# Attention blocks 4 to 7 emitted between the tiles of the projection stage, and x loaded in f32 and cast on ScalarE

## The chip, the cores and the metric

The kernel runs on the 8 cores of one Trainium2 chip. Each core does the same work on 1024 of the 8192 tokens, with all weights, and no core talks to another. The metric is the device time of the slowest core in microseconds (us). Engines: PE is the matmul engine (TensorE), ACT is ScalarE, DVE is VectorE, POOL is GpSimd, SP is the sync engine, which here only issues DMAs.

## The reference

Shapes: inputs (4, 2048, 4096) in f32, inner width 1024, 16 heads of 64, attention inside blocks of 128 tokens.

```python
x = conv_general_dilated(inputs, conv_w (3, 4096, 3072), padding='SAME') + conv_b
q, k, v = split(x, 3); reshape to blocks of 128 tokens
qh = q @ wq + bq; kh = k @ wk + bk; vh = v @ wv + bv          # 16 heads of 64
p = softmax(where(causal, (qh / 8) @ kh^T, -1e9))             # per block and head
o = (p @ vh) @ wo + bo
y = layernorm(inputs + o @ proj_w + proj_b)
out = layernorm(y + y @ W^T + b + ((y @ A^T) * probs) @ B)    # 16 experts of rank 16
```

## The kernel before

Everything is kept transposed: channels on the 128 partitions, tokens along the free dimension. A small scheduler (`Sched`) appends each instruction to the list of its engine, in the order in which the Python code emits it, with the semaphore values that it waits for. Each engine runs its list strictly in that order, so the order of emission is the order of the work. DVE, ACT and POOL instructions also wait for the one before them on their own engine. The semaphores tC, vC, cC and gC count the work of PE, DVE, ACT and POOL.

The stages, with the lines of the profile:

1. Convolution as matmuls (L325), then q and k (L382) and v (L415). Weights come in by POOL DMAs that cast f32 to bf16.
2. A first pass over the scores of the 8 blocks of 128 tokens (L456), each followed by a maximum over the block on DVE (L465, 128x2048). The even blocks use PSUM tensor psA, the odd ones psB, each of 4 banks. A short chain (L469 to L495) then turns the maxima into one negative offset per block, on all partitions (`gneg`).
3. Attention proper. For each block: 16 score matmuls (`attn_smm`, L508); then `attn_chain`: exp on ACT (L522, writes `pb`), causal mask on POOL (L526), four matmuls with a matrix of ones for the row sums (L532), reciprocal on DVE (L538, 128x2048 f32), normalisation on POOL (L541), 16 output matmuls (L550), four copies on ACT into `otb` (L566). The emission is smm(0), smm(1), chain(0), smm(2), chain(1) and so on, so on ACT the exp of block b+1 stands behind the four copies of block b.
4. `emit_p4(half)` for 512 tokens: 8 output tiles with wo (8 matmuls each, L624, evacuated by ACT at L634), then 32 tiles with projw. Such a tile is 8 matmuls (L703), one more that adds x by the identity matrix (L710, reads `xjit`), an evacuation on ACT with the bias (L719, writes `res1`), and three tiles later the statistics of the layer norm: a square on ACT (L734, writes `sqtmp`) and two matmuls with ones, one on the tile (L743) and one on its square (L750). Tiles of wo and projw go into banks 0 to 3 (psA), the statistics into banks 4 and 5. Weights stream through two buffers, `wsA` and `wsB`, one tile each, by POOL DMAs (L607, L665). The load of tile dmc+2 is emitted behind tile dmc and waits for its matmuls; behind it POOL issues the load of the x tile (L681), which casts f32 to bf16.
5. `emit_ln1_apply(half)`: the layer norm chain and its application on DVE, in groups of 2048 columns.
6. `emit_p4(1)`, then the loads of At and Bm (L852, L856), the two low rank matmul groups (`emit_ht`, L829), the feed forward (L905), the second layer norm, and the stores of the output by SP (L1005).

The order of calls is `emit_p4(0)`, `emit_ln1_apply(0)`, `emit_p4(1)`, loads of At and Bm, `emit_ht(0)`, `emit_ln1_apply(1)`. Nothing of `emit_p4(0)` stands ahead of the last attention instruction on any engine.

Of the kernel before, what the change touches and what calls it, by code (L numbers as in the profile page):

```python
# [107 lines left out]
def build_nc(taps=(), stop_after='full'):  # L108
# [338 lines left out]
    pre_m1 = []  # L447
    for b in range(NB):
        ps = pset(b % 2)
        waits = list(p2_done)  # L450
        if b >= 2:
            waits.append(("vC", pre_m1[b - 2]))
# [24 lines left out]
    S.op("tensor", lambda e: e.transpose(psB[0:1, 0:NB], negg8[0:NB, :],
                                         idf[0:NB, 0:NB]),
         wait=[("vC", v_n8)], inc="tC")
    t_tr2 = S.n("tC")  # L480
    S.op("vector", lambda e: e.tensor_copy(negrowf[:, 0:NB], psB[0:1, 0:NB]),
         wait=[("tC", t_tr2)])
    S.op("vector", lambda e: e.tensor_copy(negrowb[:, 0:NB],
                                           negrowf[:, 0:NB]))
    v_nrow = S.n("vC")
    for b in range(NB):
        def bcast(e, b=b):
            return e.matmul(psA[:, b:b + 1], ones1[:, :],
                            negrowb[0:1, b:b + 1], start=True, stop=True)
# [600 lines left out]
```

How the kernel before makes its waits and increments, by code:

```python
        def run(e, sems, fn=fn, waits=waits, inc=inc, k=k):  # L97
            for s, v in waits:
                e.wait_ge(sems[s], v)
            inst = fn(e)
            if inc is not None:
                inst.then_inc(sems[inc], k)
```

## Time and profile before

| | us |
|---|---|
| median of 3 runs (lowest, highest) | 2642.02 (2632.36, 2644.15) |
| the profiled execution | 2641.75 |
| its span on the slowest core, core 0 | 2640.2 |
| spans of the 8 cores | 2618.8 to 2640.2 |
| PE, DVE, ACT, POOL busy | 1907.6, 301.8, 270.4, 519.1 |

The span reaches from the first to the last instruction; the execution's own time is 1.55 us more. Start times in the rows count from the span's start. The stages can be found by the lines of their instructions: the attention blocks lie between 1213 and 1454 us, the first `emit_p4` between 1454 and 1635, the second between 1635 and 1823. The busy shares of a whole span say little here, since PE is the limit in the convolution and the feed forward and not in between.

### The profile page before, as it was taken

How to read it: one execution, taken by the hardware profiler on the slowest of the kernel's cores; microseconds unless marked ns; L12 is line 12 of the kernel's file. 1: busy time of each engine (PE TensorE's matmuls, PEld its weight loads, DVE VectorE, ACT ScalarE, POOL GpSimd, SP SyncE).
4: the chain of work that ended last, by engine and by line, in shares of the span. 5: the costliest groups of instructions: out<-in, count | busy, mean ns of one | idle time of the engine just before them, and what ended most of it. 6: DMA issues, size and time to landing. Idle time of an engine off the chain costs nothing.

```text
span 2640.2 us, 20188 instructions; the slowest of 8 cores (2618.8 to 2640.2 us)
## 1 busy us (share of the span) xinstructions
PE 1907.6 (72%) x8591; PEld 840.5 (32%) x8762; DVE 301.8 (11%) x166; ACT 270.4 (10%) x394; POOL 519.1 (20%) x460
## 2 busy tenths in 40 slices
PE   0499999999999999992111666654588888888810
PEld 0244444444444444442000222221233333333300
DVE  0000000000000000015443001200400000000068
ACT  0000000000000000120111123122011111111110
POOL 1121211212122121001223232232011111111058
PEclk9999999999999999995555799897799999999965
DMA  9979889898897978200000787789156556565524
GB/s 141 93 64 92 77 80 90 76 92 75 83 86 72 89 68 78 32 1 0 0 0 3 72 89 80 78 87 119 16 48 62 50 53 59 51 62 48 48 92 163
DMA packets 544524, 176.12 MB, mean 67 GB/s; under 512 B 516275, under 2 KB 528691, under 8 KB 544180
## 3 DMA queue, kind: packets, MB, share of 16 engines
q0 software_dynamic: 533632, 157.33, 61.4%
q1 hardware_dynamic: 10804, 17.50, 1.8%
q8 instruction: 70, 1.15, 0.2%
q14 instruction: 18, 0.15, 0.0%
HBM read 315.32 MB, written 16.78 MB: 126 GB/s over the span
## 4 chain that ended last, share of the span: by engine, by line
PE 67%; DMA 7%; POOL 7%; DVE 6%; ACT 6%; issue 6%; another core or an unknown queue 1%; ACTq 0%; POOLq 0%; DVEq 0%
PE psA L325 19%; PE psB L325 19%; PE psA L905 16%; DVE linv L538 4%; PE psA L703 4%; DMA wsB<-projw 3%; POOL ob L994 2%; POOL ob L990 2%; ACT sqtmp L937 1%; POOL pb L541 1%; PE psA L829 1%; POOL pb L526 1%; DMA wsA<-projw 1%; DMA Bmb<-Bm 1%; PE psA L382 1%
## 5 line engine op out<-in xcount | busy, mean ns | idle before, releaser
L325 PE MATMUL psA<-xb,cwb 128*128 128x512 bf16 x2258 | 499.4, 380 | 101.7 <-DMA cwb<-cw 99.2
L325 PE MATMUL psB<-xb,cwb 128*128 128x512 bf16 x2258 | 496.6, 378 | 2.5
L325 PEld LDWEIGHTS psA<-xb,cwb 128*128 128x128 bf16 x2304 | 223.8, 97 | 375.9 <-issue 102.9
L288 POOL DMA_DIRECT2D cwb<-cw x144 | 164.8, 1174 | 844.1 <-PE psA L325 416.2
L325 PEld LDWEIGHTS psB<-xb,cwb 128*128 128x128 bf16 x2304 | 223.2, 97 | 274.9
L905 PE MATMUL psA<-x1bA,wsA 128*128 128x512 bf16 x499 | 112.2, 379 | 1.9 <-DVE hb L839 1.3
L905 PE MATMUL psA<-x1bA,wsB 128*128 128x512 bf16 x504 | 112.5, 379 | 0.4
L879 POOL DMA_DIRECT2D wsA<-Wt x32 | 36.6, 1149 | 338.7 <-PE psB L954 238.4
L783 DVE TENSOR_TENSOR tmp<-tmp,tmp 128x512 f32<-128x512 f32 x4 | 2.8, 692 | 813.0 <-ACT tmp L778 812.9
L954 PE MATMUL psB<-sqtmp,ones_s 128*128 128x512 bf16 x62 | 23.3, 376 | 89.3 <-ACT sqtmp L937 88.9
L879 POOL DMA_DIRECT2D wsB<-Wt x32 | 36.6, 1148 | 255.0 <-PE psB L954 253.1
L703 PE MATMUL psA<-a1b,wsA 128*128 128x512 bf16 x252 | 72.5, 437 | 18.3 <-DMA wsA<-projw 18.1
L750 PE MATMUL psB<-sqtmp,ones_s 128*128 128x512 bf16 x62 | 24.3, 392 | 83.4 <-ACT sqtmp L734 83.0
L703 PE MATMUL psA<-a1b,wsB 128*128 128x512 bf16 x252 | 68.9, 419 | 16.0 <-DMA wsB<-projw 15.8
L347 DVE TENSOR_SCALAR qkvb<-psA,convb_s 128x512 bf16<-128x512 f32 x8 | 6.0, 750 | 568.8 <-PE psA L325 568.8
L905 PEld LDWEIGHTS psA<-x1bA,wsA 128*128 128x128 bf16 x512 | 49.9, 98 | 59.1 <-issue 1.5
L905 PEld LDWEIGHTS psA<-x1bA,wsB 128*128 128x128 bf16 x512 | 50.0, 98 | 57.8
L719 ACT ACTIVATE res<-psA,projb_s 128x512 bf16<-128x512 f32 x64 | 44.0, 687 | 216.0 <-PE psA L710 210.5
L526 POOL TENSOR_TENSOR pb<-pb,maskt 128x2048 bf16<-128x2048 bf16 x8 | 32.4, 4045 | 160.8 <-ACT pb L522 160.8
L347 DVE TENSOR_SCALAR qkvb<-psB,convb_s 128x512 bf16<-128x512 f32 x8 | 6.0, 750 | 492.1 <-PE psB L325 492.1
L337 ACT ACTIVATE qkvb<-psB,convb_s 128x512 bf16<-128x512 f32 x16 | 11.0, 687 | 487.1 <-PE psB L325 487.1
L538 DVE RECIPROCAL linv<-psB 128x2048 f32<-128x2048 f32 x4 | 51.8, 12958 | 67.1 <-PE psB L532 67.1
(145 smaller groups left out, 1575.1 us busy)
## 6 DMA issues: line engine op xcount, KB each, us to landing
cwb<-cw POOLq DMA_DIRECT2D x144, 512.0 KB, 22.0
wsA<-Wt POOLq DMA_DIRECT2D x32, 512.0 KB, 10.3
wsB<-Wt POOLq DMA_DIRECT2D x32, 512.0 KB, 10.5
outT<-ob SPq DMA_DIRECT2D x64, 256.0 KB, 2.1
xb<-xT POOLq DMA_DIRECT2D x4, 2052.0 KB, 45.8
wsA<-projw POOLq DMA_DIRECT2D x32, 256.0 KB, 5.3
wsB<-projw POOLq DMA_DIRECT2D x32, 256.0 KB, 5.4
xjit<-xT POOLq DMA_DIRECT2D x64, 128.0 KB, 5.1
```

What stands on the lines that cost most here:

```text
L288: return e.dma_start(out=dst, in_=src)
L325: return e.matmul(pbank(bank), buf[:, (w * 32 + dc) * 128:(w * 32 + dc + 1) * 128], xb[:, dc * (T + 2) + tokc * 512 + w: dc * (T + 2) + to ...
L382: return e.matmul(pbank(bank), wcs[dc][:, hc * 128:hc * 128 + 128], qkvb[:, (qoff + dc) * 1024 + tokc * 512: (qoff + dc) * 1024 + tokc * 5 ...
L526: S.op("gpsimd", lambda e, pb=pb: e.tensor_mul(pb[:, :], pb[:, :], maskt[:, :]), wait=[("cC", st["exp"])], inc="gC")
L538: S.op("vector", lambda e, ps=ps, lv=lv: e.reciprocal(lv[:, :], ps[:, :]), wait=[("tC", st["lmm"])])
L541: S.op("gpsimd", lambda e, pb=pb, lv=lv: e.tensor_mul(pb[:, :], pb[:, :], lv[:, :]), wait=[("vC", st["recip"])], inc="gC")
L703: return e.matmul(pbank(bank), buf[:, wc * 128:wc * 128 + 128], a1b[:, wc * TH:(wc + 1) * TH], start=first, stop=False)
L719: return e.activation(res1_ap(dmc), pbank(bank), AF.Identity, bias=projb[:, dmc:dmc + 1], scale=1.0)
L879: return e.dma_start(out=dst, in_=src)
L905: return e.matmul(pbank(bank), buf[:, dc * 128:dc * 128 + 128], x1b_ap(half, dc), start=first, stop=False)
L990: return e.tensor_add(ob[slot][:, :], res2_ap(dc)[:, hofs:hofs + TH], nm_t[:, :])
L994: return e.tensor_mul(ob[slot][:, :], ob[slot][:, :], rs_t[:, :])
```

## The change

Blocks 0 to 3 are worked off as before, but with the exp and mask of a block (`attn_chain_pre`) emitted apart from the rest of it (`attn_lo`: row sums, reciprocal, normalisation, output matmuls, copies). Blocks 4 to 7 are cut into 13 pieces: four score passes for the maxima, the short chain for their offsets (`emit_finish`, now called twice, each time for four blocks), and for each block one piece with the scores, exp and mask (`_smm47`) and one with the rest (`_lo47`). `emit_p4(0, slots=attn_rest)` emits one piece ahead of each of its first 13 tiles: 8 tiles of wo and the projw tiles 0 to 4. These pieces use psB alone, and the first half's tiles use banks 0 and 1, its statistics banks 2 and 3.

The x tile is now loaded in f32 by SP into `xjit`, in both halves, and an ACT instruction (`xcast`) turns it into bf16 in `xjb`, which the matmul with the identity reads. The loads of wo wait for the end of the v stage in place of the output matmuls of blocks 6 and 7, but they still stand on POOL behind the work of block 3. Several tensors move in SBUF: `res1` is split in two parts, `a1b`, `pb0`, `pb1`, `hb` and others get other addresses; the load of Bm therefore waits for the last matmul of `emit_p4(1)`. The evacuations of the first half's tiles 8 to 23 wait for the scores of block 7, those from 24 on for its output matmuls.

On PE, from the row sums of the last block but one that stands ahead of the wo tiles. Before, blocks 6 and 7 stand there (L532 row sums, L550 output, L624 wo tiles):

```order
L532 MATMUL psA<-pb_102,ones_s 128x512 x4
L550 MATMUL psA<-pb_102,vtb 64x128 x16
L532 MATMUL psB<-pb_103,ones_s 128x512 x4
L550 MATMUL psB<-pb_103,vtb 64x128 x16
L624 MATMUL psA<-otb,wsA 128x512 x8
L624 MATMUL psA<-otb,wsB 128x512 x8
L624 MATMUL psA<-otb,wsA 128x512 x8
```

Now blocks 2 and 3 end there, and the first score passes follow between the tiles (L544 row sums, L562 output, L467 score pass for the maxima, L681 wo tiles):

```order
L544 MATMUL psA<-pb_102,ones_s 128x512 x4
L562 MATMUL psA<-pb_102,vtb 64x128 x16
L544 MATMUL psB<-pb_103,ones_s 128x512 x4
L562 MATMUL psB<-pb_103,vtb 64x128 x16
L467 MATMUL psB<-qhb,khb 128x128 x16
L681 MATMUL psA<-otb,wsA 128x512 x8
L467 MATMUL psB<-qhb,khb 128x128 x16
L681 MATMUL psA<-otb,wsB 128x512 x8
```

A few tiles later on PE, blocks 4 and 5 (L516 scores):

```order
L516 MATMUL psB<-qhb,khb 128x128 x16
L681 MATMUL psA<-otb,wsB 128x512 x8
L544 MATMUL psB<-pb_102,ones_s 128x512 x4
L562 MATMUL psB<-pb_102,vtb 64x128 x16
L681 MATMUL psA<-otb,wsA 128x512 x8
L516 MATMUL psB<-qhb,khb 128x128 x16
L681 MATMUL psA<-otb,wsB 128x512 x8
```

One tile stands between the scores of a block and its row sums, and none between the row sums and the output matmuls.

On ACT, among the projw tiles, before (L719 evacuation, L734 square):

```order
L719 ACTIVATE res_113<-psA,projb_s 128x512 [waits tC,cC]
L734 ACTIVATE sqtmp<-res_113 128x512 [waits cC]
L719 ACTIVATE res_113<-psA,projb_s 128x512 [waits tC,cC]
L734 ACTIVATE sqtmp<-res_113 128x512 [waits cC]
L719 ACTIVATE res_113<-psA,projb_s 128x512 [waits tC,cC]
```

and now (L788 evacuation, L745 cast, L802 square; x0 and x1 are the semaphores of the loads of x):

```order
L788 ACTIVATE res1hi<-psA,projb_s 128x512 [waits tC,cC]
L745 ACTIVATE xjb_118<-xjit_116 128x512 [waits x0,cC]
L802 ACTIVATE sqtmp<-res1hi 128x512 [waits cC]
L788 ACTIVATE res1hi<-psA,projb_s 128x512 [waits tC,cC]
L745 ACTIVATE xjb_119<-xjit_117 128x512 [waits x1,cC]
L802 ACTIVATE sqtmp<-res1hi 128x512 [waits cC]
```

The cast of tile dmc+2 now stands between the evacuation of tile dmc and the square of tile dmc-3.

The diff, cut to its core:

```diff
-    nm2 = sb("nm2", OFF_SPARE, (128, TH), F32)
-    rstd2 = sb("rstd2", OFF_SPARE + 2048, (128, TH), F32)
+    nm2 = sb("nm2", OFF_LINV + 8192, (128, TH), F32)
+    rstd2 = sb("rstd2", OFF_LINV + 10240, (128, TH), F32)
...
-    hb = sb("hb", OFF_HBOX, (128, 2048), BF16)
+    hb = sb("hb", OFF_SPARE, (128, 2048), BF16)
...
-    pb0 = sb("pb0", REG1, (128, 2048), BF16)
-    pb1 = sb("pb1", REG1 + 4096, (128, 2048), BF16)
+    pb0 = sb("pb0", REG1 + 16384, (128, 2048), BF16)
+    pb1 = sb("pb1", REG1 + 20480, (128, 2048), BF16)
...
-    res1 = sb("res1", REG2, (128, 32 * TH), BF16)
-    a1b = sb("a1b", REG2 + 32768, (128, WC * TH), BF16)
-    xjit0 = sb("xjit0", REG2 + 40960, (128, TH), BF16)
-    xjit1 = sb("xjit1", REG2 + 41984, (128, TH), BF16)
+    res1lo = sb("res1lo", REG1 + 32768, (128, 8 * TH), BF16)
+    res1hi = sb("res1hi", REG2, (128, 24 * TH), BF16)
+    a1b = sb("a1b", REG1 + 24576, (128, WC * TH), BF16)
+    xjit0 = sb("xjit0", REG0 + 49152, (128, TH), F32)
+    xjit1 = sb("xjit1", REG0 + 51200, (128, TH), F32)
+    xjb0 = sb("xjb0", REG0 + 53248, (128, TH), BF16)
+    xjb1 = sb("xjb1", REG0 + 54272, (128, TH), BF16)
...
-    pre_m1 = []
-    for b in range(NB):
-        ps = pset(b % 2)
-        waits = list(p2_done)
-        if b >= 2:
-            waits.append(("vC", pre_m1[b - 2]))
+    p2_t_end = S.n("tC")
+    pre_m1 = {}
+    blk_oevac = {}
...
+        pre_m1[b] = S.n("vC")
+
+    def emit_finish(blo, bhi, psm, coloff):
+        nb_ = bhi - blo
+        v_pre = S.n("vC")
+        S.op("tensor", lambda e, psm=psm: e.transpose(
+            psm[0:nb_, 0:128], m1all[:, blo:bhi], idf[:, :]),
+            wait=[("vC", v_pre)], inc="tC")
+        t1 = S.n("tC")
+        S.op("vector", lambda e, psm=psm: e.reduce_max(
+            negg8[0:nb_, :], psm[0:nb_, 0:128], axis=AX.X, negate=True),
+            wait=[("tC", t1)])
+        v8 = S.n("vC")
+        S.op("tensor", lambda e, psm=psm: e.transpose(
+            psm[0:1, 256:256 + nb_], negg8[0:nb_, :], idf[0:nb_, 0:nb_]),
+            wait=[("vC", v8)], inc="tC")
+        t2 = S.n("tC")
+        S.op("vector", lambda e, psm=psm: e.tensor_copy(
+            negrowf[:, 0:nb_], psm[0:1, 256:256 + nb_]), wait=[("tC", t2)])
+        S.op("vector", lambda e: e.tensor_copy(
+            negrowb[:, 0:nb_], negrowf[:, 0:nb_]))
+        vr = S.n("vC")
+        for j in range(nb_):
+            def bcast(e, j=j, psm=psm):
+                return e.matmul(psm[:, coloff + j:coloff + j + 1], ones1[:, :],
+                                negrowb[0:1, j:j + 1], start=True, stop=True)
+            S.op("tensor", bcast, wait=[("vC", vr)],
+                 inc="tC" if j == nb_ - 1 else None)
+        tb = S.n("tC")
+        S.op("vector", lambda e, psm=psm: e.tensor_copy(
+            gneg[:, blo:bhi], psm[:, coloff:coloff + nb_]), wait=[("tC", tb)])
+        return ("vC", S.n("vC"))
+
+    def attn_smm(b, ps, extra=()):
...
-    def attn_chain(b):
-        ps = pset(b % 2)
+    def attn_chain_pre(b, ps):
...
+        st["pb"], st["lv"] = pb, lv
+
+    def attn_lo(b, ps):
+        st = blk_state[b]
+        pb, lv = st["pb"], st["lv"]
...
-    attn_smm(0)
-    for b in range(1, NB):
-        attn_smm(b)
-        attn_chain(b - 1)
-    attn_chain(NB - 1)
-    p3_t_done = S.n("tC")
-    p3_done = [("cC", S.n("cC")), ("vC", S.n("vC")), ("tC", p3_t_done),
-               ("gC", S.n("gC"))]
-
-    def flat_oevac():
+    for b in range(4):
+        ps = pset(b % 2)
+        extra = [("vC", pre_m1[b - 2])] if b >= 2 else []
+        emit_pre(b, ps, extra)
+    v_gnegA = emit_finish(0, 4, psA, 256 + 8)
+    attn_smm(0, psA, [v_gnegA])
+    attn_chain_pre(0, psA)
+    attn_smm(1, psB, [v_gnegA, ("vC", pre_m1[3])])
+    attn_chain_pre(1, psB)
+    attn_lo(0, psA)
+    attn_smm(2, psA, blk_oevac[0])
+    attn_chain_pre(2, psA)
+    attn_lo(1, psB)
+    attn_smm(3, psB, blk_oevac[1])
+    attn_chain_pre(3, psB)
+    attn_lo(2, psA)
+    attn_lo(3, psB)
+    p3a_done = [("cC", S.n("cC")), ("vC", S.n("vC")), ("gC", S.n("gC")),
+                ("tC", S.n("tC"))]
+
+    attn_rest = []
+    def _pre47(b):
+        def go():
+            extra = list(blk_oevac[3]) if b == 4 else [("vC", pre_m1[b - 1])]
+            emit_pre(b, psB, extra)
+        return go
+    def _fin47():
+        def go():
+            v = emit_finish(4, 8, psB, 256 + 8)
+            blk_state["gnegB"] = v
+        return go
+    def _smm47(b):
+        def go():
+            extra = [blk_state["gnegB"]]
+            if b > 4:
+                extra += blk_oevac[b - 1]
+            attn_smm(b, psB, extra)
+            attn_chain_pre(b, psB)
+        return go
+    def _lo47(b):
+        def go():
+            attn_lo(b, psB)
+        return go
+    attn_rest = [_pre47(4), _pre47(5), _pre47(6), _pre47(7), _fin47(),
+                 _smm47(4), _lo47(4), _smm47(5), _lo47(5), _smm47(6),
+                 _lo47(6), _smm47(7), _lo47(7)]
...
-    def emit_p4(half):
+    def emit_p4(half, slots=None):
         nonlocal tile_i
         hofs = half * TH
-        entry_tc = ("tC", S.n("tC"))
...
-            waits = [("tC", blk_state[6 + (wc % 2)]["omm"])]
+            waits = [("tC", p2_t_end)]
...
-        a1_gate = flat_oevac()
+        a1_gate = flat_oevac(range(4) if half == 0 else range(4, 8))
         for wc in range(WC):
+            hit_slot()
             par = wc % 2
             buf = wsA if par == 0 else wsB
-            bank = p45_bank(tile_i)
+            bank = wc % 2 if half == 0 else tile_i % 4
...
-        b1, b2 = 4, 5
+        b1, b2 = (2, 3) if half == 0 else (4, 5)
...
+            xcb = xjb0 if par == 0 else xjb1
             sem = "x0" if par == 0 else "x1"
             xw = []
             if xj_free[par] is not None:
                 xw.append(xj_free[par])
-            elif half == 0:
-                xw.append(("tC", blk_state[5]["omm"]))
             else:
-                xw.append(entry_tc)
+                xw.append(("tC", conv_all_mm))
+                if half == 1:
+                    xw.append(entry_cc)
             def xdma(e, dmc=dmc, xbuf=xbuf, hofs=hofs):
                 return e.dma_start(
                     out=xbuf[:, :],
                     in_=xT[dmc * 128:(dmc + 1) * 128, 1 + hofs:1 + hofs + TH])
-            S.op("gpsimd", xdma, wait=xw, inc=sem, k=16)
-            xj_ld[dmc] = (sem, S.n(sem))
+            S.op("sync", xdma, wait=xw, inc=sem, k=16)
+            ld = (sem, S.n(sem))
+            def xcast(e, xbuf=xbuf, xcb=xcb):
+                return e.activation(xcb[:, :], xbuf[:, :], AF.Copy)
+            S.op("scalar", xcast, wait=[ld])
+            xj_ld[dmc] = ("cC", S.n("cC"))
 
         emit_pw_load(0)
...
-            bank = p45_bank(tile_i)
+            xcb = xjb0 if par == 0 else xjb1
...
+            xj_free[par] = ("tC", t_grp)
             pw_ = [("tC", t_grp)]
-            if half == 1 and dmc < 2:
+            if half == 0:
+                if 8 <= dmc < 24:
+                    pw_.append(("tC", blk_state[7]["smm"]))
+                elif dmc >= 24:
+                    pw_.append(("tC", blk_state[7]["omm"]))
+            elif dmc < 2:
...
-    emit_p4(0)
+    emit_p4(0, slots=attn_rest)
+    p3_done = [("cC", S.n("cC")), ("vC", S.n("vC")), ("gC", S.n("gC")),
+               ("tC", S.n("tC"))]
     emit_ln1_apply(0)
     emit_p4(1)
...
+        S.op("gpsimd", bmdma, wait=[p4_t_end], inc="w2", k=16)
```

## Rows read from the trace of the kernel before

Columns of a stretch of time: from and to, length, then busy time and number of instructions of PE, PE weight loads, DVE, ACT and POOL, the granted clock of PE as a share of 2.4 GHz, the share of the DMA engines and GB/s.

**Rows 1.** Busy time by stage, attention and first projw tiles.

```profile
1213.00:1454.00 241.00, 32.71 (x284) 19.44 (x288) 103.66 (x8) 34.67 (x40) 66.79 (x18) 0.50 0.02 2
...
1488.00:1636.00 148.00, 93.80 (x347) 35.78 (x355) 0.00 (x0) 42.40 (x65) 44.76 (x62) 0.92 0.84 87
```

Columns of a timeline: start, length, engine, line, operation, tile written and tiles read, shapes, count, and in brackets the idle time before it with what ended it.

**Rows 2.** Timeline of the first two attention blocks.

```profile
1222.94 12.96 DVE L538 RECIPROCAL linv<-psA 128x2048 f32<-128x2048 f32 x1 [10.05 <-PE psA L532]
1236.11 4.08 POOL L541 TENSOR_TENSOR pb<-pb,linv 128x2048 bf16<-128x2048 bf16 x1 [15.35 <-DVE linv L538]
...
1240.33 1.06 PE L550 MATMUL psA<-pb,vtb 128*64 128x128 bf16 x16 [17.56 <-POOL pb L541]
1241.55 2.64 ACT L566 ACTIVATE otb<-psA 64x512 bf16<-64x512 f32 x4 [24.98 <-PE psA L550]
1244.28 1.97 ACT L522 ACTIVATE pb<-psB,gneg 128x2048 bf16<-128x2048 f32 x1
...
1244.44 1.42 PE L508 MATMUL psA<-qhb,khb 64*128 64x128 bf16 x16 [3.05 <-ACT otb L566]
1246.45 4.05 POOL L526 TENSOR_TENSOR pb<-pb,maskt 128x2048 bf16<-128x2048 bf16 x1 [6.27 <-ACT pb L522]
...
1250.64 1.86 PE L532 MATMUL psB<-pb,ones_s 128*128 128x512 bf16 x4 [4.78 <-POOL pb L526]
...
1252.68 12.96 DVE L538 RECIPROCAL linv<-psB 128x2048 f32<-128x2048 f32 x1 [16.78 <-PE psB L532]
```

**Rows 3.** Timeline of the score pass and the first scores.

```profile
1200.70 2.29 DVE L465 TENSOR_REDUCE m1all<-psA 128x1 f32<-128x2048 f32 x1
...
1207.89 2.29 DVE L465 TENSOR_REDUCE m1all<-psB 128x1 f32<-128x2048 f32 x1
...
1213.04 1.10 PE L508 MATMUL psA<-qhb,khb 64*128 64x128 bf16 x13 [0.49 <-DVE gneg L493]
```

**Rows 4.** Timeline of PE, first wo tile and projw tile 4.

```profile
1454.12 3.57 PE L624 MATMUL psA<-otb,wsA 128*128 128x512 bf16 x8 [4.55 <-DMA wsA<-wo]
...
1507.42 3.22 PE L703 MATMUL psA<-a1b,wsA 128*128 128x512 bf16 x8 [1.21 <-DMA wsA<-projw]
```

**Rows 5.** Timeline of one projw tile and the start of the next.

```profile
1560.33 1.89 PE L703 MATMUL psA<-a1b,wsA 128*128 128x512 bf16 x8
...
1562.59 0.69 ACT L719 ACTIVATE res<-psA,projb_s 128x512 bf16<-128x512 f32 x1 [2.62 <-PE psA L710]
1563.37 0.63 ACT L734 ACTIVATE sqtmp<-res 128x512 bf16<-128x512 bf16 x1
...
1564.14 0.38 PE L750 MATMUL psB<-sqtmp,ones_s 128*128 128x512 bf16 x1 [1.49 <-ACT sqtmp L734]
...
1565.37 3.15 PE L703 MATMUL psA<-a1b,wsB 128*128 128x512 bf16 x8 [0.85 <-DMA wsB<-projw]
```

**Rows 6.** Timeline of PE, wo tiles and projw tile 3 of the second half.

```profile
1635.37 2.96 PE L624 MATMUL psA<-otb,wsA 128*128 128x512 bf16 x8
...
1651.07 3.50 PE L624 MATMUL psA<-otb,wsA 128*128 128x512 bf16 x8 [2.16 <-DMA wsA<-wo]
...
1659.75 1.89 PE L624 MATMUL psA<-otb,wsA 128*128 128x512 bf16 x8 [3.36 <-DMA wsA<-wo]
...
1684.23 2.55 PE L703 MATMUL psA<-a1b,wsB 128*128 128x512 bf16 x7 [2.30 <-DMA wsB<-projw]
```

**Rows 7.** Time to landing of the output stores issued by SP.

```profile
DMA to landing us min/median/max: 2.0/2.1/3.0
```

**Rows 8.** Time to landing of the loads of x issued by POOL.

```profile
DMA to landing us min/median/max: 4.4/5.1/7.4
```

**Rows 9.** Timeline at the end of the second half.

```profile
1812.45 1.71 POOL L852 DMA_DIRECT2D atb<-At  x1
...
1822.39 0.59 PE L750 MATMUL psB<-sqtmp,ones_s 128*128 128x512 bf16 x1
1844.06 16.47 PE L829 MATMUL psA<-x1bA,atb 128*128 128x512 bf16 x63 [21.08 <-DMA Bmb<-Bm]
```

More of the change, by code:

```diff
@@ L226, in res1_ap, with res1_grp @@
     def res1_ap(c):
-        return res1[:, c * TH:(c + 1) * TH]
+        if c < 8:
+            return res1lo[:, c * TH:(c + 1) * TH]
+        return res1hi[:, (c - 8) * TH:(c - 7) * TH]
+    def res1_grp(g):
+        if g < 2:
+            return res1lo[:, g * 2048:(g + 1) * 2048]
+        return res1hi[:, (g - 2) * 2048:(g - 1) * 2048]
     def x1b_ap(half, c):
@@ L445, in qk_slice, with emit_pre @@
                    (h // 2) * 1024 + b * 128:(h // 2) * 1024 + b * 128 + 128]
[L447 to L452 removed]
+    p2_t_end = S.n("tC")
+    pre_m1 = {}
+    blk_oevac = {}
+    blk_state = {}
+    def emit_pre(b, ps, extra=()):
+        waits = list(p2_done) + list(extra)
         horder = list(range(0, H, 2)) + list(range(1, H, 2))
@@ L477, in build_nc @@
[L477 to L489, printed above, removed]
-        S.op("tensor", bcast, wait=[("vC", v_nrow)],
-             inc="tC" if b == NB - 1 else None)
@@ L492, in build_nc @@
-    t_bc = S.n("tC")
-    S.op("vector", lambda e: e.tensor_copy(gneg[:, 0:NB], psA[:, 0:NB]),
-         wait=[("tC", t_bc)])
-    v_gneg = S.n("vC")
-    blk_oevac = {}
-    blk_state = {}
-    def attn_smm(b):
-        ps = pset(b % 2)
-        waits = [("vC", v_gneg)]
-        if b >= 2:
-            waits.extend(blk_oevac[b - 2])
+        pre_m1[b] = S.n("vC")
[29 more added lines that the diff above has]
+        return ("vC", S.n("vC"))
@@ L505, in attn_smm @@
+    def attn_smm(b, ps, extra=()):
+        waits = list(extra)
         horder = list(range(0, H, 2)) + list(range(1, H, 2))
@@ L586, in build_nc, with hit_slot @@
     ln_state = {}
-    def p45_bank(i):
-        return i % 4
-    def emit_p4(half):
+    def emit_p4(half, slots=None):
         nonlocal tile_i
         hofs = half * TH
-        entry_tc = ("tC", S.n("tC"))
+        entry_cc = ("cC", S.n("cC"))
+        slot_i = [0]
+        def hit_slot():
+            if slots and slot_i[0] < len(slots):
+                cb = slots[slot_i[0]]
+                if cb is not None:
+                    cb()
+            slot_i[0] += 1
         wo_ld = {}
@@ L692, in emit_p4 @@
         for dmc in range(DC):
+            hit_slot()
             par = dmc % 2
             buf = wsA if par == 0 else wsB
-            xbuf = xjit0 if par == 0 else xjit1
-            bank = p45_bank(tile_i)
+            xcb = xjb0 if par == 0 else xjb1
+            bank = dmc % 2 if half == 0 else tile_i % 4
             waits = [pw_ld[dmc], a1_done]
@@ L708, in emit_p4, with pxadd @@
                 waits = []
-            def pxadd(e, dmc=dmc, bank=bank, xbuf=xbuf):
-                return e.matmul(pbank(bank), idb[:, :], xbuf[:, :],
+            def pxadd(e, dmc=dmc, bank=bank, xcb=xcb):
+                return e.matmul(pbank(bank), idb[:, :], xcb[:, :],
                                 start=False, stop=True)
@@ L809, in emit_ln1_apply @@
         for g in range(8):
-            r = res1[:, g * 2048:(g + 1) * 2048].rearrange(
-                "p (c f) -> p c f", c=4)
+            r = res1_grp(g).rearrange("p (c f) -> p c f", c=4)
             xo = _x1_grp(half, g).rearrange("p (c f) -> p c f", c=4)
```

21 lines of the change are left out of this document (6 added, 15 removed).

## The prediction, made before the changed kernel was run

> **What bounds the kernel now.** I read the page first for the slices in which PE is not busy, then busy time by stage, then the chain of waits, and last the timelines of single blocks and tiles.
>
> In the attention stage PE is busy 32.7 of 241 us and granted 0.50 of its clock, and the DMA engines are 2% busy [rows 1]. The blocks form one serial chain: reciprocal 12.96 us, normalisation 4.08, output matmuls 1.06, four copies 2.64, exp of the next block 1.97, mask 4.05, row sums 1.86, and the next reciprocal starts 29.74 us after the last [rows 2]. 1222.94 + 7 x 29.74 is 1431.12, where the eighth starts, and the first wo tile follows 23.0 us later, at 1454.12 [rows 4]. Most of those 23.0 us is the same reciprocal and normalisation, then the first load of wo.
>
> In the projection stage the reader is to see which wait ends last in a tile [rows 5]. PE runs 8 matmuls from 1560.33, the evacuation starts at 1562.59, the square at 1563.37 directly behind it, and the matmul on the square at 1564.14 after 1.49 us of idle PE. PE stands still for ACT in every tile, because the square of tile dmc-3 is queued behind the evacuation of tile dmc. An undisturbed tile takes 2.26 + 1.55 + 0.21 = 4.02 us. Late loads of projw add to it, so that the stretch from tile 4 to the end of the first half (1507.42 to 1635.37, [rows 4, 6]) takes 4.57 us per tile for 28 tiles. The stretch from tile 3 to the end of the second half (1684.23 to 1823.0, [rows 6, 9]) takes 4.79 for 29.
>
> **The change, part by part.** All of it is counted against the profiled execution, 2641.75 us, which agrees with the median of the runs shown, 2642.02.
>
> *Blocks 0 to 3, up to the first wo tile.* Four score passes fewer stand ahead: one takes (1207.89 - 1200.70) / 3 = 2.40 us [rows 3], so the first reciprocal starts 9.6 us earlier, at 1213.3. The exp and mask of the next block now run under the reciprocal. From the start of one reciprocal to the next there remain: normalisation ended at 17.25 us, output matmuls at 18.45, copies at 21.25, scores (1.42) at 22.9, and 2.04 from the start of the row sums to the reciprocal, with the small gaps 25.1 us [rows 2]. The fourth block's scores are done by then, so its spacing is 18.45 + 0.1 + 2.04 = 20.6. The fourth reciprocal starts at 1213.3 + 2 x 25.1 + 20.6 = 1284.1, and the first wo tile 23.0 later at 1307.1. The load of wo is no earlier than that, since on POOL it is queued behind the normalisation of block 3. The score pass of block 4 hides under it.
>
> *Blocks 4 to 7 among the tiles.* Row sums, reciprocal, normalisation and output matmuls of a block follow each other on PE with no tile between, so 18.45 + 2.04 = 20.5 us of PE waiting per block stays, as before. A tile covers only part of the exp and mask, which end 6.7 us after the scores (1.97 + 4.05 and gaps). At the low clock a wo tile is 3.4 us and a projw tile with its identity matmul 3.9. So up to projw tile 4: four wo tiles with three score passes (4 x 3.4 + 3 x 1.6 = 18.4), the short chain 2.9 (from 1210.2, the end of the last maximum, to 1213.04, [rows 3]), a wo tile 3.4, then for block 4: scores 1.6, exp and mask 6.7, the rest 20.5; a tile 3.4; for block 5 the same 28.8; a tile 3.9; blocks 6 and 7 each 1.6 + 8.1 + 20.5 = 30.2, since their exp stands on ACT behind a cast that waits for its load (+1.4); a tile 3.9 between. That sums to 18.4 + 2.9 + 3.4 + 28.8 + 3.4 + 28.8 + 3.9 + 30.2 + 3.9 + 30.2 = 153.9. Tile 4 starts at 1307.1 + 153.9 = 1461.0 in place of 1507.42: **46.4 us gained**. I hold this good to 15 us either way: less where the tiles run at full clock (1.6 us each), more where a wo load is late (2.2 to 3.4 us before, [rows 6]).
>
> *The cast on ACT.* The square of tile dmc-3 now stands behind the cast of tile dmc+2. That cast waits for a load that SP may only issue once the matmuls of tile dmc are done, since they free the buffer. So the latency of a DMA, which nobody waited for before, enters every tile. No row of this kernel shows a load by SP under the projw traffic. The nearest rows are the stores by SP of the same 256 KB, 2.0 to 3.0 us to landing with median 2.1 [rows 7], and above them the loads of x by POOL, 4.4 to 7.4 with median 5.1, which stand behind a load of projw [rows 8]. I take the stores, since the new load also has a queue of its own and is issued ahead of the next load of projw, and keep 5.1 as the upper end. The cast is taken at the 0.63 us of the square [rows 5], an ACT pass over the same 128x512. From the start of the evacuation the square then starts at 2.1 + 0.1 + 0.63 + 0.1 = 2.9 us in place of 0.78: 2.15 more, so 6.2 us per tile.
>
> By the Trainium skill ("DMA: Bandwidth & Descriptors", section "Anatomy of one DMA", which is about DMAs issued by POOL), a load costs about 2.0 us fixed plus its bytes over 436 GB/s, which is an estimate of 2.6 us for 256 KB. By that page the tile would be 6.7 us instead of 6.2, and the sum below 27 us higher. No load by SP in this trace can decide between them.
>
> *The clock.* PE would be idle some 3.3 us in one piece in each tile. The wo tiles show what such gaps do: after 2.16 us of idle PE the 8 matmuls took 3.50 us, after 3.36 once 1.89 [rows 6], and after 1.49 and 0.85 with one matmul between them 3.15 [rows 5]. These are the granted levels of 1.2 and 2.4 GHz; the stage as a whole had 0.92 before [rows 1]. I count the 1.6 us of a low tile in two tiles of three, 1.1 us, and 0.2 for a landing above the median under load. That gives **7.5 us per tile**; with every tile at full clock it is 6.2, with every tile low 7.8.
>
> The Trainium skill ("TensorE: Matmul & The Clock Gate", section on why this matters) asks to keep long idle gaps out from between bursts of matmuls. By it every one of these tiles would be low, 7.8 us, and the sum 16 us higher. The 1.89 us tile after the longest gap speaks against so strict a rule.
>
> Tiles 4 to 29 of the first half: 26 x 7.5, the last two without a cast 2 x 4.0, the end of the statistics 2.2, together 205.2 in place of 127.95: **77.3 lost**. Tiles 3 to 29 of the second half: 27 x 7.5 + 10.2 = 212.7 in place of 138.8: **73.9 lost**. The waits for projw that are in the old numbers vanish under the longer tile: a tile's load has two periods, about 13 us. POOL is free of the issues of x, which saves nothing since it is not late.
>
> *At and Bm.* PE begins the low rank matmuls 31.6 us after At is issued (1812.45 to 1844.06), having been idle since 1823.0 [rows 9]. The distance from that issue to the end of the statistics grows by about 3 us with the longer tile, so the wait shrinks by **3**. Bm now waits for the end of the statistics, but it is queued behind At anyway. If that queue were empty by then, it would cost up to 3 instead.
>
> The other new addresses, the split of `res1`, and the waits of evacuations for block 7 cost nothing: block 7 is done by tile 4, ahead of tile 8. In the second half the first loads of x no longer come behind wo, worth up to 2 us that I leave out.
>
> Sum: 2641.75 - 46.4 + 77.3 + 73.9 - 3 = 2743.6, so **2744 us**. Each 0.1 us of a tile's period is worth 5.3 us, for 53 tiles.
>
> **The rivals.**
>
> *The load of x lands early enough (faster).* The place is the cast on ACT, the price the time from the tile's end to the landing. The gain of 49.4 us is used up once 53P + 20.4 exceeds 266.75 by that much, so at P = 5.6 us, which means a landing within 1.5 us. At 1.0 us and the full clock P is 5.1 and the time 2617. For it: the rows are of stores to HBM, a load into SBUF may be quicker, and issue by SP avoids POOL's queue. Against it: the fastest of the stores took 2.0 us [rows 7].
>
> *The load lands as late as it did from POOL.* With 5.1 us and low tiles P is 10.8 and the time 2744 + 53 x 3.3 = 2919. For it: the DMA engines were 84% busy in this stage [rows 1], with 8 cores reading. Against it: the longer tile itself thins that traffic out.
>
> *The interleaving gains nothing.* If the tiles do not overlap with anything, because each block's chain still holds PE, and late loads come on top, the 46.4 us go: 2790. For it: only one tile stands inside each block's chain. Against it: the shorter spacing of blocks 0 to 3 does not depend on tiles.
>
> *The change does not do what it says.* If ACT were not in order the cast would hold up nobody. Its order and the 1.49 us wait speak against that; I count it with the first rival.
>
> **How the numbers follow.** Forecast, with P between 6 and 9: 0.84. Late landing: 0.05. Interleaving worth nothing: 0.03. Early landing: 0.06. An accidental balance: 0.02. Within the forecast P = 6.2 with 10 us more gain on the attention side gives 2665, and P = 8.7 (every tile low, landing at 3.0) gives 2808; with 25 us more for attention or landing it is 2833. The range is 2665 to 2833. About 0.5% (13 us) is what a measurement of this kernel can tell from no change. Faster by more: 0.06, within: 0.02, slower by more: 0.92.
>
> **What would show it.** In the changed profile ACT should wait for the load of x before nearly every cast, and PE for the square some 3.5 us in each tile in place of 1.49. Tiles of `emit_p4(1)` should start 7 to 8 us apart with a granted clock well under 0.9, and waits for projw should be gone. The first wo tile should start near 1307 and projw tile 4 near 1461. Reciprocals of blocks 0 to 2 should be 25.1 us apart. I am wrong if the second half's tiles stay under 5.6 us, or if tile 4 starts after 1490.

## The result: 5.9% slower

The changed kernel takes 2796.82 us (median), the kernel before 2643.95 us in the same comparisons. The ratio is 1.0586, 95% interval 1.0566 to 1.0606. The forecast was 2744 us with a range of 2665 to 2833 and a chance of 0.92 for slower, so the sign and the range held and the size was too small: 102 us of loss were forecast, 154 us were measured between the two profiled executions (2641.75 and 2795.61 us). Both kernels have now and then an execution some hundred us longer, in which the cores of one die show a lower clock; the ratios leave those out.

**The attention side.** Start of the reciprocals in the changed kernel (timeline of DVE: start, length, engine, line, operation, tiles, shapes, count, idle time before), to be held against [rows 2]:

```profile
1211.80 12.96 DVE L550 RECIPROCAL linv<-psA 128x2048 f32<-128x2048 f32 x1 [10.05 <-PE psA L544]
1236.71 12.96 DVE L550 RECIPROCAL linv<-psB 128x2048 f32<-128x2048 f32 x1 [11.96 <-PE psB L544]
1261.62 12.96 DVE L550 RECIPROCAL linv<-psA 128x2048 f32<-128x2048 f32 x1 [11.95 <-PE psA L544]
1282.07 12.96 DVE L550 RECIPROCAL linv<-psB 128x2048 f32<-128x2048 f32 x1 [7.49 <-PE psB L544]
...
1334.73 12.96 DVE L550 RECIPROCAL linv<-psB 128x2048 f32<-128x2048 f32 x1 [11.73 <-PE psB L544]
1366.29 12.96 DVE L550 RECIPROCAL linv<-psB 128x2048 f32<-128x2048 f32 x1 [18.60 <-PE psB L544]
1400.55 12.96 DVE L550 RECIPROCAL linv<-psB 128x2048 f32<-128x2048 f32 x1 [21.30 <-PE psB L544]
```

Blocks 0 to 3 are 24.9, 24.9 and 20.5 us apart, where 25.1, 25.1 and 20.6 were forecast. Blocks 4, 5 and 6 are 31.6 and 34.3 us apart (32.2 and 34.1 forecast), longer than the 29.74 us of before. Of the two tiles in such a spacing the one ahead of the scores adds its 3.6 us to the chain, where the other runs under exp and mask; the longer spacing also holds the cast that waits for its load, ahead of the exp on ACT. And the exp of these blocks does not run under the reciprocal of the block before, as it does for blocks 1 to 3. The tiles on PE, first wo tile and projw tile 4, to be held against [rows 4]:

```profile
1305.32 2.43 PE L681 MATMUL psA<-otb,wsA 128*128 128x512 bf16 x7 [0.33 <-issue]
...
1453.09 3.59 PE L766 MATMUL psA<-a1b,wsA 128*128 128x512 bf16 x8
```

Forecast were 1307.1 and 1461.0 us; before it was 1454.12 and 1507.42. So projw tile 4 starts 54.3 us earlier than before, 8 us more than forecast.

**The projection tiles.** One tile in the timeline (PE matmuls, L788 evacuation, L745 cast, L802 square, L818 the matmul on the square), to be held against [rows 5]:

```profile
1590.27 0.58 PE L818 MATMUL psA<-sqtmp,ones_s 128*128 128x512 bf16 x1 [3.85 <-ACT sqtmp L802]
...
1590.65 3.33 PE L766 MATMUL psA<-a1b,wsA 128*128 128x512 bf16 x8
...
1594.35 0.69 ACT L788 ACTIVATE res1hi<-psA,projb_s 128x512 bf16<-128x512 f32 x1 [4.23 <-PE psA L773]
...
1597.00 0.63 ACT L745 ACTIVATE xjb<-xjit 128x512 bf16<-128x512 f32 x1 [1.96 <-DMA xjit<-xT]
1597.72 0.63 ACT L802 ACTIVATE sqtmp<-res1hi 128x512 bf16<-128x512 bf16 x1
...
1598.49 0.58 PE L818 MATMUL psA<-sqtmp,ones_s 128*128 128x512 bf16 x1 [4.08 <-ACT sqtmp L802]
```

The square follows 3.37 us behind the start of the evacuation, in place of 0.78. Between them lie 1.96 us in which ACT waits for the load of x, and the cast. PE stands still for 4.08 us, and its 8 matmuls take 3.33 us, mostly at the low level of the clock (3.62 us where all of them are), where they took 1.89 at the high one. From one square's matmul to the next it is 8.22 us here.

The loads of x and who waits for them (all of the kernel):

```profile
L745 ACT ACTIVATE xjb<-xjit x64: 629/629/631, 1361.0 to 1967.1; 128x512 bf16<-128x512 f32 x64
...
  DMA xjit<-xT: 122.9, 60
...
DMA to landing us min/median/max: 2.6/2.6/6.9
```

Busy time of the stretch from the first to the last matmul on a square in the second half (columns as in [rows 1]: stretch, length, busy time of PE, weight loads, DVE, ACT, POOL, granted clock, DMA share, GB/s); first of the changed kernel, then of the kernel before:

```profile
1742.10:1980.70 238.60, 124.62 (x308) 42.03 (x315) 0.00 (x0) 55.10 (x85) 24.39 (x27) 0.70 0.46 66
```

```profile
1688.90:1822.40 133.50, 81.88 (x309) 31.45 (x315) 0.00 (x0) 38.75 (x59) 44.98 (x60) 0.92 0.84 86
```

The same 28 tiles take 238.6 us in place of 133.5, at a granted clock of 0.70 in place of 0.92, with the DMA engines less busy than before. The chain of waits through one such tile holds the load of x (start, length, what):

```profile
1594.27 2.58 DMA xjit<-xT
```

It starts with the end of PE's tile, and its 2.58 us stand on the chain. At the end of the second half the statistics end and the low rank matmuls begin (PE first, then the loads of At, L924, and Bm, L928, on POOL; to be held against [rows 9]):

```profile
1980.69 0.38 PE L818 MATMUL psB<-sqtmp,ones_s 128*128 128x512 bf16 x1
1998.28 16.37 PE L898 MATMUL psA<-x1bA,atb 128*128 128x512 bf16 x63 [17.21 <-DMA Bmb<-Bm]
```

```profile
1962.97 1.68 POOL L924 DMA_DIRECT2D atb<-At  x1
1981.62 1.09 POOL L928 DMA_DIRECT2D Bmb<-Bm  x2 [16.97 <-PE psB L818]
```

PE waits 17.2 us there, 21.1 before. POOL held the load of Bm back for 17.0 us, until the statistics were done.

### The profile page after: what moved, and what is told of

The parts are those of the page before. It is cut to its first block, busy times and chain, and to the rows that moved or that the text cites. A ratio compares the mean times of both kernels' runs of the same rounds, so it can differ in the third digit from the quotient of the medians.

```text
span 2794.0 us, 20400 instructions; the slowest of 8 cores (2781.0 to 2794.0 us)
## 1 busy us (share of the span) xinstructions
PE 1982.9 (71%) x8591; PEld 858.1 (31%) x8764; DVE 302.3 (11%) x170; ACT 310.7 (11%) x458; POOL 484.0 (17%) x396
## 4 chain that ended last, share of the span: by engine, by line
PE 67%; DMA 9%; ACT 6%; POOL 6%; DVE 5%; issue 5%; another core or an unknown queue 1%; ACTq 0%; POOLq 0%; DVEq 0%; SPq 0%
PE psA L335 18%; PE psB L335 16%; PE psA L977 15%; PE psA L766 7%; DMA xjit<-xT 5%; DVE linv L550 4%; DMA cwb<-cw 2%; POOL ob L1066 2%; POOL ob L1062 2%; ACT sqtmp L1009 1%; ACT sqtmp L802 1%; ACT xjb L745 1%; POOL pb L553 1%; PE psA L898 1%
## 5 line engine op out<-in xcount | busy, mean ns | idle before, releaser
L766 PE MATMUL psA<-a1b,wsA 128*128 128x512 bf16 x252 | 109.7, 610 | 16.7 <-ACT sqtmp L802 8.6
L766 PE MATMUL psA<-a1b,wsB 128*128 128x512 bf16 x250 | 102.6, 580 | 1.0 <-issue 1.0
L818 PE MATMUL psB<-sqtmp,ones_s 128*128 128x512 bf16 x31 | 17.0, 549 | 114.7 <-ACT sqtmp L802 114.3
L818 PE MATMUL psA<-sqtmp,ones_s 128*128 128x512 bf16 x31 | 16.3, 526 | 109.9 <-ACT sqtmp L802 109.6
L550 DVE RECIPROCAL linv<-psB 128x2048 f32<-128x2048 f32 x6 | 77.7, 12958 | 92.3 <-PE psB L544 92.3
L1026 PE MATMUL psB<-sqtmp,ones_s 128*128 128x512 bf16 x62 | 23.3, 376 | 88.8 <-ACT sqtmp L1009 88.4
L562 PE MATMUL psB<-pb,vtb 128*64 128x128 bf16 x96 | 6.4, 312 | 105.1 <-POOL pb L553 105.1
L722 POOL DMA_DIRECT2D wsA<-projw x32 | 28.2, 882 | 225.1 <-PE psA L773 219.0
```

The source lines that it names most:

```text
L550: S.op("vector", lambda e, ps=ps, lv=lv: e.reciprocal(lv[:, :], ps[:, :]), wait=[("tC", st["lmm"])])
L722: return e.dma_start(out=dst, in_=src)
L766: return e.matmul(pbank(bank), buf[:, wc * 128:wc * 128 + 128], a1b[:, wc * TH:(wc + 1) * TH], start=first, stop=False)
L818: return e.matmul(pbank(b2), ones128[:, :], sqtmp[:, (dmc % 2) * 512: (dmc % 2) * 512 + 512], start=(dmc == 0), stop=(dmc == DC - 1), skip ...
```

## The experiments

Each is given with its edit and the expectation on record. "Before" in the ratios is the kernel before, run on the same chip.

### The square ahead of the cast

```diff
-  evacuation(dmc); cast(dmc + 2); square(dmc - 3)
+  evacuation(dmc); square(dmc - 3); cast(dmc + 2)
-            S.op("scalar", xcast, wait=[ld])          # in emit_xj_load
+            if dmc + 2 < DC:                          # behind emit_stats
+                emit_xj_cast(dmc + 2)
```

> The changed kernel with one move on ACT: the cast of tile dmc+2 stands behind the square of tile dmc-3 instead of ahead of it. Theory A (the wait of the cast for its load of x holds up the square, and with it PE, in every tile): the tile falls from 8.5 us to 4.0 to 4.6, on 53 tiles some 4.2 us each, so 223 us less than the changed kernel: 2560 to 2610 us. Rival B (the f32 loads by SP, or the traffic they add, slow the stage, wherever the cast stands): within 30 us of the changed kernel, 2770 to 2800. Rival C (the low clock keeps itself up once it is there): tiles of 5.5 to 6 us, 2650 to 2680.

Measured: 2586.07 us, ratio 0.9794 (0.9768 to 0.982). One tile of it (L798 evacuation, L812 square, L752 cast, L776 matmuls, L828 matmul on the square):

```profile
1551.11 0.69 ACT L798 ACTIVATE res1hi<-psA,projb_s 128x512 bf16<-128x512 f32 x1 [0.55 <-PE psA L783]
...
1551.89 0.63 ACT L812 ACTIVATE sqtmp<-res1hi 128x512 bf16<-128x512 bf16 x1
...
1552.66 0.38 PE L828 MATMUL psA<-sqtmp,ones_s 128*128 128x512 bf16 x1 [1.49 <-ACT sqtmp L812]
...
1552.88 1.89 PE L776 MATMUL psA<-a1b,wsB 128*128 128x512 bf16 x8
1553.83 0.63 ACT L752 ACTIVATE xjb<-xjit 128x512 bf16<-128x512 f32 x1 [1.32 <-DMA xjit<-xT]
```

The load of x is as late as before, and ACT still waits for it (1.32 us), but after the square, in time that nobody needs. PE's idle time is 1.49 us again and its matmuls are at 1.89. The stretch of the 28 tiles takes 135.5 us, at a granted clock of 0.92. The move is worth some 210 us against the changed kernel. B is out: where the cast does not block the square, the f32 loads by SP cost a few us at most (135.5 us for the stretch against 130.5 with the loads of the next run). C is out as well: the clock is back at the 0.92 of before without further help.

### The interleaving alone

```diff
-            S.op("sync", xdma, wait=xw, inc=sem, k=16)     # and the cast on ACT
+            S.op("gpsimd", xdma, wait=xw, inc=sem, k=16)   # bf16 xjit, cast by the DMA
```

> The changed kernel with the loads of x as in the kernel before: issued by POOL, cast on the way, no cast on ACT. The rest of the change stays. Theory A: only the gain of the interleaving is left, 54 us up to projw tile 4 and a few us at the end: 2575 to 2605 us, tiles of 4.0 to 4.8 us. Rival (the interleaving itself, with two banks for the tiles and the waits of evacuations, makes the first half slow): 2640 or more.

Measured: ratio 0.9776 (0.9738 to 0.9814), about 59 us less than before; the profiled execution took 2574.65 us. The stretch of the 28 tiles takes 130.5 us, so the rival is out. The forecast gain (46.4 us on the attention side and 3 at the end) was a little low, and the rest of the change costs nothing that shows.

### The x path alone

```diff
 # in the kernel before
-            S.op("gpsimd", xdma, wait=xw, inc=sem, k=16)
+            S.op("sync", xdma, wait=xw, inc=sem, k=16)
+            S.op("scalar", xcast, wait=[(sem, S.n(sem))])
```

The tiles for x get other addresses, and the first two loads of the first half wait for the output matmuls of block 7 in place of block 5.

> The kernel before with the x path alone: f32 loads by SP, cast on ACT between evacuation and square, no interleaving. Theory A: 53 tiles go from 4.6 or 4.8 to 8.5 us, about 205 us more than before: 2835 to 2860 us. Rival D (the long tile needs the interleaving, for instance since the low clock of the attention stage is carried into the tiles): well under 2750.

Measured: 2857.28 us, ratio 1.082 (1.0796 to 1.0845). Who held up the matmul on the square (L756) on PE (engine, tile, line: us in sum, times):

```profile
  ACT sqtmp L740: 234.0, 59
```

59 waits with 234 us in sum. D is out. The two parts of the change account for the whole: 0.9776 x 1.082 = 1.0578, and the whole change measures 1.0586.

### Four buffers for x

```diff
+    xjit2, xjit3                                 # two more f32 tiles
-                emit_xj_load(dmc + 2)            # waits for the matmuls of tile dmc
+                emit_xj_cast(dmc + 2)            # same place, ahead of the square
+                emit_xj_load(dmc + 4)            # waits for the cast of tile dmc
```

> The changed kernel with four f32 buffers for x in place of two; each load is issued two tiles earlier, right after the cast that frees its buffer, and the order on ACT stays evacuation, cast, square. Theory A (it is the latency of the load, 2.6 us, and the low clock that it brings, not the cast's own 0.63 us): tiles of 4.7 to 5.0 us, 2590 to 2620 us. Rival E (the cast as work on ACT, or its place, is what costs): 2700 or more.

Measured: 2676.95 and 2680.70 us in two runs, which is too few for a ratio. It lies between the two theories. A fast and a slow tile (L801 evacuation, L755 cast, L817 square, L833 matmul on the square, L780 matmuls):

```profile
1561.85 0.38 PE L833 MATMUL psA<-sqtmp,ones_s 128*128 128x512 bf16 x1 [2.00 <-ACT sqtmp L817]
...
1562.06 1.89 PE L780 MATMUL psA<-a1b,wsB 128*128 128x512 bf16 x8
...
1565.10 0.63 ACT L755 ACTIVATE xjb<-xjit 128x512 bf16<-128x512 f32 x1
1565.82 0.63 ACT L817 ACTIVATE sqtmp<-res1hi 128x512 bf16<-128x512 bf16 x1
...
1566.81 3.58 PE L780 MATMUL psA<-a1b,wsA 128*128 128x512 bf16 x8 [2.43 <-ACT sqtmp L817]
...
1573.02 0.38 PE L833 MATMUL psA<-sqtmp,ones_s 128*128 128x512 bf16 x1 [2.21 <-ACT sqtmp L817]
```

No cast waits for its load any more, so 119 us of the changed kernel's loss (2795.61 - 2676.95, the profiled executions) came from the latency and what hung on it. But its own 0.63 us ahead of the square makes PE's idle stretch 2.0 to 2.4 us instead of 1.49, and the 8 matmuls then run mostly low (3.58 against 1.89). At the high level the tiles would take 4.74 us (4.02 of an undisturbed tile and 0.72 for the cast); on average the 28 of them take 6.5, at a granted clock of 0.63:

```profile
1679.00:1859.90 180.90, 119.52 (x307) 40.30 (x315) 0.00 (x0) 55.10 (x85) 24.39 (x27) 0.63 0.59 82
```

So 0.72 us of work costs 2.4 us over the undisturbed tile. The next two runs ask whether that is the clock.

### Filling the idle time, two buffers

```diff
                 S.op("tensor", mm1, ...)
+                if half == 1 and dmc < DC - 3:
+                    for r in range(8):      # into PSUM bank 7, which nobody reads
+                        S.op("tensor", lambda e: e.matmul(pbank(7), ones128[:, :], a1b[:, 0:TH], ...))
                 S.op("tensor", mm2, ...)
```

> The changed kernel with 8 extra matmuls of 128x512 in each tile 3 to 31 of the second half, put on PE between the two statistics matmuls, where PE is idle for about 4 us; they write a PSUM bank that nobody reads. Theory A1 (of the 8.5 us of a tile some 1.7 are the low clock, which the idle PE brings): the second half's tiles fall to 6.7 to 7.1 us, 26 tiles, 37 to 46 us less than the changed kernel: 2751 to 2760 us. Rival (the matmuls are slow for another reason, such as weight loads or reads of SBUF under the DMA writes): no change or longer, 2790 to 2850.

Measured: 2758.38 us, ratio 1.042 (1.0339 to 1.0501), 38 us less than the changed kernel though PE does 232 more matmuls. One of the shortest tiles of the second half (L819 the extra matmuls):

```profile
1804.65 0.38 PE L824 MATMUL psB<-sqtmp,ones_s 128*128 128x512 bf16 x1 [2.34 <-ACT sqtmp L802]
...
1804.87 1.89 PE L766 MATMUL psA<-a1b,wsB 128*128 128x512 bf16 x8
...
1807.02 1.89 PE L819 MATMUL psB<-a1b,ones_s 128*128 128x512 bf16 x8
...
1811.24 0.38 PE L824 MATMUL psB<-sqtmp,ones_s 128*128 128x512 bf16 x1 [2.33 <-ACT sqtmp L802]
```

This tile takes 6.59 us with all matmuls at the high level. The clock of the stretch is 0.95, and its 28 tiles take 200 us, 1.4 us less each than in the changed kernel:

```profile
1740.40:1940.40 200.00, 130.78 (x539) 54.68 (x539) 0.00 (x0) 55.10 (x85) 24.39 (x27) 0.95 0.56 78
```

The rival is out. Not every tile is like the one shown: of the 25 from 1748.1 to 1924.4 us, 4 still have low matmuls, and the other 21 take 6.6 to 7.3 us, 6.85 on average. With the order of the changed kernel a tile is thus 6.6 to 6.9 us at the full clock and 8.5 us as it ran. So the low clock costs 1.7 to 1.9 us a tile, and the work and latency on ACT 2.6 to 2.8 us over the 4.02 of an undisturbed tile.

### Four buffers and the idle time filled

The two edits above together, with 4 extra matmuls in place of 8.

> The kernel with four x buffers, with 4 extra matmuls of 128x512 between the two statistics matmuls of each tile of the second half. With four buffers no cast waited for its load any more, but a tile still took 6.4 us in the second half and its 8 matmuls ran now at the high, now at the low clock. Theory A1 (the cast's 0.72 us of work ahead of the square lengthens PE's idle stretch from 1.49 to 2.2 us, and that alone lets the clock fall in about every other tile): with the stretch filled again the tile is 4.74 us, 40 to 45 us less than with four buffers, 2632 to 2645 us, at a granted clock of about 1.0. Rival (the later projw loads or the traffic of x set the 6.4 us): no change, 2677, or longer by the extra matmuls, 2700.

Measured: 2637.63 us, ratio 0.9954 (0.9935 to 0.9974), 41 us less than with four buffers alone. One tile with its extra matmuls (L780 the tile's own, L834 the extra matmuls, L839 matmul on the square):

```profile
1744.87 0.38 PE L839 MATMUL psB<-sqtmp,ones_s 128*128 128x512 bf16 x1 [1.35 <-ACT sqtmp L817]
1745.09 1.89 PE L780 MATMUL psA<-a1b,wsA 128*128 128x512 bf16 x8
...
1747.24 1.03 PE L834 MATMUL psB<-a1b,ones_s 128*128 128x512 bf16 x4
1749.62 0.38 PE L839 MATMUL psB<-sqtmp,ones_s 128*128 128x512 bf16 x1 [1.35 <-ACT sqtmp L817]
```

4.75 us from one matmul on the square to the next, as worked out, and with no low matmul in any tile but one at the end; the stretch of the 28 tiles takes 140.2 us at a granted clock of 0.98, where it was 180.9 at 0.63. The first half, which was not filled, keeps its slow tiles:

```profile
1563.07 0.58 PE L839 MATMUL psA<-sqtmp,ones_s 128*128 128x512 bf16 x1 [2.00 <-ACT sqtmp L817]
1563.44 3.62 PE L780 MATMUL psA<-a1b,wsA 128*128 128x512 bf16 x8
...
1569.92 0.58 PE L839 MATMUL psA<-sqtmp,ones_s 128*128 128x512 bf16 x1 [2.00 <-ACT sqtmp L817]
```

Those are 6.85 us apart, at 3.62 us for the 8 matmuls. The same kernel thus has both kinds of tile, with the same order on ACT and the same loads. That settles what the four buffers left open: the clock is the rest.

### The exp ahead of the rest of the block before

```diff
 # in the kernel before
-    for b in range(1, NB):
-        attn_smm(b)
-        attn_chain(b - 1)
+    for b in range(1, NB):
+        attn_smm(b)
+        attn_chain_pre(b)      # exp and mask of block b
+        attn_lo(b - 1)         # the rest of block b - 1
```

> The kernel before with one change: the exp and mask of block b+1 are emitted ahead of the rest of block b, for all eight blocks, and nothing is moved into the projection stage. Theory F (most of what the attention side gains comes from this order and not from the tiles between the pieces): reciprocals 24.9 us apart in place of 29.7 and the last 20.5, so 6 x 4.8 + 9.2 = 38 us less than before: 2600 to 2612 us. Rival (the gain comes from the tiles between the pieces): 2635 to 2645 us.

Measured: 2616.68 us, ratio 0.9858 (0.9809 to 0.9907). The reciprocals are where F puts them:

```profile
1222.02 12.96 DVE L544 RECIPROCAL linv<-psA 128x2048 f32<-128x2048 f32 x1 [10.06 <-PE psA L538]
1246.93 12.96 DVE L544 RECIPROCAL linv<-psB 128x2048 f32<-128x2048 f32 x1 [11.95 <-PE psB L538]
...
1371.48 12.96 DVE L544 RECIPROCAL linv<-psA 128x2048 f32<-128x2048 f32 x1 [11.95 <-PE psA L538]
1391.93 12.96 DVE L544 RECIPROCAL linv<-psB 128x2048 f32<-128x2048 f32 x1 [7.49 <-PE psB L538]
```

From the first to the last it is 169.9 us, before it was 208.2 (7 x 29.74, [rows 2]): 38.3 less. The ratio stands for 38 us (25 to 51 by its interval), and the time lies 3 to 5 us above the range expected. In the profiled execution the first wo tile starts 39.3 us earlier than before (1414.83), and the second half's first one, at 1612.85, only 22.5 us earlier: some 17 us are given back in the first half of the projection stage. The trace shows where: PE waits 15.7 us for loads of projw there, 7.2 before, and 9 tiles have low matmuls in place of 5. It differs from core to core: from the first to the last matmul on a square in that half the eight cores take 119 to 146 us, and took 118 to 129 before. F holds for the attention side: this order alone, for all eight blocks and without any tile in between, takes 38 us out of it. How much of that reaches the end is less sure, between 25 us (the two profiled executions) and the 38 of the ratio, where the interleaving of the change brings 59 by its ratio. In the change itself the order acts on three of the seven spacings (4.8, 4.8 and 9.3 us by its reciprocals).

### Square ahead of the cast, and the pieces spread

```diff
-    attn_rest = [pre4, pre5, pre6, pre7, fin, smm4, lo4, smm5, lo5, smm6, lo6, smm7, lo7]
+    attn_rest = [pre4, pre5, pre6, pre7, fin + smm4, sum4, None, norm4 + out4,
+                 smm5, sum5, None, norm5 + out5, smm6, sum6, None, norm6 + out6,
+                 smm7, None, sum7, None, None, norm7, out7]
```

`None` is a tile with no piece ahead of it.

> The kernel with the square ahead of the cast, and the attention pieces of blocks 4 to 7 spread further: the row sums and reciprocal in one slot, normalisation and output matmuls two tiles later, block 7 until projw tile 14. Theory A: the block chain of about 30 us now covers four tiles in place of two, so about 45 us come off: 2520 to 2550 us. Rival (a later piece on POOL or ACT holds up the loads or evacuations of the tiles): equal to the kernel with the square ahead of the cast, or slower.

Measured: 2548.45 us, ratio 0.9628 (0.949 to 0.9766), 38 us less than with the square ahead of the cast alone, where some 45 were expected, and the best of all. Between the row sums and the output matmuls of block 5 two tiles now run (L549 row sums, L802 and L809 tiles, L575 output matmuls):

```profile
1365.00 1.86 PE L549 MATMUL psB<-pb,ones_s 128*128 128x512 bf16 x4 [5.60 <-POOL pb L533]
1366.66 3.62 PE L802 MATMUL psA<-a1b,wsB 128*128 128x512 bf16 x8
...
1370.46 1.89 PE L802 MATMUL psA<-a1b,wsA 128*128 128x512 bf16 x8
...
1384.37 1.06 PE L575 MATMUL psB<-pb,vtb 128*64 128x128 bf16 x16 [11.80 <-POOL pb L562]
```

11.8 us of waiting remain there, where 17.5 us stood in the changed kernel.

## Why the prediction came out as it did

**Blocks 0 to 3 and 4 to 7 (46.4 us gained): right.** 54.3 us by the start of tile 4, of which 1.5 are a stage of convolution and q, k, v that ended that much earlier in this run. The spacings of blocks 0 to 3 agree to 0.2 us. The rest of the difference is that wo tiles and score passes ran partly at the high clock (1.90 and 0.86 us), which I had named as a bound.

**The cast on ACT: the mechanism was right and is shown.** The order alone, with the same loads and the same work, is worth some 210 us, and the x path alone on the kernel before costs 8.2%.

**The 7.5 us of a tile: the term that was mis-sized.** From tile 4 to tile 30 of the first half it was 8.57 us (1453.09 to 1676.01 for 26 tiles), in the second 8.71 (1733.81 to 1968.97 for 27). 26 x 1.07 + 27 x 1.21 = 60 us, and the ends of the two halves took some 3 us more. Against that stand 8 us more gained for attention, 3 in the second half's wo tiles and first projw tiles, and 1 at At and Bm. Together that is the 52 us by which the forecast fell short. Two numbers in it were off. The landing took 2.6 us, not the 2.1 of the stores [rows 7] with 0.2 for load, and with the cast (0.63 us, as assumed) the work and latency on ACT came to 2.6 to 2.8 us a tile where I had 2.35. The Trainium skill ("DMA: Bandwidth & Descriptors", section "Anatomy of one DMA") gave an estimate of 2.6 us for this size, and the trace agrees with it, though that section speaks of DMAs issued by POOL and this one is issued by SP. The larger error was the clock: I counted the low level in two tiles of three, and it was there in all of them, at least for part of the tile. The filled kernel puts it at 1.7 to 1.9 us a tile (8.5 against 6.6 to 6.9), where I had 1.1. The Trainium skill ("TensorE: Matmul & The Clock Gate", section "Why this matters for your kernels") warns of long idle gaps between bursts; with it every tile is low, and the rows of this kernel agree with it more than the one fast wo tile of [rows 6] on which I leaned. A long gap is not needed for it, though: with four buffers the idle stretches were 2.0 to 2.4 us, and the mean clock was 0.63. My signs said tiles 7 to 8 us apart in the second half, and they were 8.7.

**At and Bm (3 us): right in its number, by luck.** The wait of PE shrank from 21.1 to 17.2 us, but not as reasoned. From the issue of At to the end of the statistics it was 10.5 us before and is 18.1 now, 7.6 more and not 3. And Bm was not queued behind At any more: its load was held for 17.0 us until the statistics were done and then took the whole wait, so that PE began 35.3 us after the issue of At and not 31.6. The longer distance alone would have left a wait of 13.5 us; the 3.7 us that the late Bm cost made up for the difference. I had named this as a possible loss of up to 3 us and left it out of the sum.

**The rivals.** An early landing is out: the fastest load took 2.6 us, and 1.5 was needed. A landing as late as from POOL is out as a rule, the longest was 6.9 us. The interleaving is not worthless (59 us by itself), but part of what it gains, 25 to 38 us, can be had by the early exp alone.

**What stays open.** The early exp alone gives back part of its gain to waits for projw; why these loads come later there, and why on some cores only, was not tried. The four buffers have only two runs behind them, so their time is known less well than the others, though its tiles can be read from the trace.

## What to carry to other kernels

On an engine that works its list in order, look at what a new instruction waits for before looking at what it costs: put a wait behind everything that others are waiting for, not in the middle. A latency that enters a loop costs twice when PE is the one that idles, first the latency and then the matmuls that follow at the lower clock; here some 2.7 us brought 1.7 to 1.9 more. And when a large rearrangement gains something, try the smallest part of it alone, since here one move in the emission order took 38 us out of the attention stage and 25 to 38 us off the time, against 59. Last, a term that comes out right may hold two errors: look whether the wait ended for the reason given, as at Bm.
